# Sending part of an edge join through DRAM, centring the nodes first, and a ten-step threshold search, in a graph-and-experts kernel

**Profiler page.** How to read it: one execution, slowest core, us unless ns; L and a number is a source line. 1 busy time by engine, 2 the same in 40 slices (tenths; PEclk the granted TensorE clock), 3 DMA queues, 4 the chain that set the end, 5 groups by cost and what they waited for, 6 DMA issues and landing times. The chain is left out here.

```text
span 1426.9 us, 26585 instructions
## 1 busy us (share of the span) xinstructions
PE 1307.8 (92%) x7019; PEld 782.7 (55%) x7019; DVE 1038.0 (73%) x2533; ACT 821.0 (58%) x2049; POOL 847.4 (59%) x892
## 2 busy tenths in 40 slices
PE   6786799999999999999999999999981599999996
PEld 1473465555555555555555555555581466666653
DVE  7879599999999999999999989999877412222110
ACT  3769677777777777777777777777553011111111
POOL 5258577777777777777777777777400344444411
PEclk7699899999999999999999999999995599999998
DMA  7315133444443444444433333333533145555521
GB/s 249 164 44 164 28 114 114 124 124 127 128 124 110 126 129 125 124 126 143 126 110 111 114 112 110 109 113 113 84 135 128 59 140 164 167 165 165 166 43 18
DMA packets 66654, 172.57 MB, mean 121 GB/s; under 512 B 15016, under 2 KB 23576, under 8 KB 65975
## 3 DMA queue, kind: packets, MB, share of 16 engines
q0 software_dynamic: 44208, 105.65, 26.8%
q1 hardware_dynamic: 22398, 66.38, 13.8%
HBM read 148.64 MB, written 18.08 MB: 117 GB/s over the span
## 5 line engine op out<-in xcount | busy, mean ns | idle before, releaser
L1146 PE MATMUL PS<-prod,oneh 128*64 128x256 f32 x2052 | 470.5, 382 | 6.7 <-DVE region_s L960 3.6
L580 POOL DMA_INDIRECT recs<-rec_d,inv_i x342 | 323.9, 947 | 113.2 <-issue 68.1
L591 POOL DMA_INDIRECT gath<-table_d,recs x342 | 324.6, 949 | 106.2 <-issue 77.8
L1146 PEld LDWEIGHTS PS<-prod,oneh 128*64 128x64 f32 x2052 | 268.3, 137 | 203.8 <-issue 86.5
L723 ACT ACTIVATE oneh<-oneh,recs 128x64 f32<-128x64 f32 x1026 | 282.2, 338 | 142.1 <-DVE oneh L937 139.3
L1139 PE MATMUL PS<-prod,oneh 128*64 128x256 f32 x1368 | 355.6, 392 | 0.0
L1127 PE MATMUL PS<-wf_sb,h_t 128*128 128x512 f32 x684 | 332.1, 608 | 2.9 <-DVE h_t L923 2.9
L948 DVE TENSOR_TENSOR prod<-PS,gath 128x768 f32<-128x768 f32 x342 | 323.8, 947 | 0.0
L960 DVE TENSOR_TENSOR region_s<-region_s,PS 128x512 f32 x342 | 231.8, 678 | 15.5 <-issue 12.0
L730 ACT COPY PS<-c_rep 128x512 f32<-128x512 f32 x338 | 190.9, 584 | 85.6 <-DVE prod L948 84.9
L946 DVE TENSOR_TENSOR prod<-PS,gath 128x256 f32<-128x256 f32 x342 | 143.2, 419 | 58.4 <-DMA gath<-table_d,recs 49.2
(11 more groups left out here) (277 smaller groups left out, 1467.0 us busy)
## 6 DMA issues: line engine op xcount, KB each, us to landing
region_r<-wu SPq DMA_DIRECT2D x16, 512.0 KB, 4.3
region_r<-wd SPq DMA_DIRECT2D x16, 512.0 KB, 4.9
region_u<-wu SPq DMA_DIRECT2D x16, 512.0 KB, 4.1
region_u<-wd SPq DMA_DIRECT2D x16, 512.0 KB, 4.7
recs<-rec_d,inv_i POOLq DMA_INDIRECT x342, 2.5
gath<-table_d,recs POOLq DMA_INDIRECT x342, 3.3
region_u<-rec_in SPq DMA_DIRECT2D x1, 5168.0 KB, 15.4
rec_d<-region_u SPq DMA_DIRECT2D x1, 5168.0 KB
```

The lines of the kernel that those rows point to most:

```text
L580: nc.gpsimd.indirect_dma_start(out=recs[:, q % RING, k, :], out_offset=None, in_=rec_d, in_offset=bass.IndirectOffsetOnAxis(ap=inv_i[:, t: ...
L591: nc.gpsimd.indirect_dma_start(out=gath[:, t % GRING, :], out_offset=None, in_=table_d, in_offset=bass.IndirectOffsetOnAxis(ap=recs[:, q % ...
L1146: return nc.tensor.matmul(to, oneh[:, slot, 1 + i, :], prod[:, slot, P_Q:P_B + i + 1:1 + i, :], start=i == 0, stop=i == 2, skip_group_chec ...
```

**Old kernel.**

| | us |
|---|---|
| median of 3 runs | 1429.13 (1428.96 to 1431.19) |
| the profiled execution | 1428.74, span 1426.9 |
| PE busy | 1307.8 (92% of the span) |
| DVE, ACT, POOL busy | 1038.0, 821.0, 847.4 |
| mean granted PE clock | 0.953 |

**Reference program.**

```python
x = x + gnn(layernorm(x), src, dst, edge_attr_20, edge_weight, edge_attr_3, ...)
x = x + ffn(layernorm(x)[None], Wg, W1, b1, W2, b2)[0]
```

```python
agg = jax.ops.segment_sum(x_ij, idx_i, num_segments=n)
```

```python
S = jax.nn.softmax(x @ Wg, axis=-1)
G, I = jax.lax.top_k(jnp.swapaxes(S, 1, 2), 312)
hmid = jax.nn.gelu(einsum(ex, W1) + b1, approximate=False)
out = einsum(hmid, W2) + b2
new_x = zeros.at[batch, I].add(G[..., None] * out)
```

**Patch.** Six edits come together.

- Join: 56 of the 323 columns (48, 52, ... 268) are no longer looked up by one-hots. POOL sends their names with 56 indirect transfers of 128 x 4 bytes to a cleared list `names_d` in DRAM, at the address slot x 344 + tile; SP then loads the list, and `read_names` takes the greater of it and PE's name. POOL makes no one-hots any more. ACT starts with column 12 and takes five of nine from 120 to 229, four elsewhere.
- Order of loads: x, weights, edges. POOL does `weights` ahead of `lengths`.
- Nodes are centred only, before the transposes, which now lie ahead of all columns; the scale is applied in `evacuate_table`.
- DVE's reciprocal moves from `pick_places` to behind column 32.
- Search: ten steps of three bits, with seven levels compared at once on 125 nodes; PE adds the ten node blocks with bf16 ones. The ranking is done by bf16 matmuls on the 125 x 80 layout. The small constants go to POOL.
- Block three: the list matmuls follow each single one-hot; row transposes go chunk by chunk into four PSUM banks, and ACT shares their evacuation.

```diff
-ALONE = 24
+ALONE = 12
-LATE = 144
+LATE = 120
+LAST_BUSY = 230
+    return n >= ALONE and n % 9 in ((1, 3, 5, 7, 8) if LATE <= n < LAST_BUSY else (1, 3, 5, 7))
+SENT = slice(48, 48 + 4 * 56, 4)
+COLUMNS = [n for n in range(NCOLS) if n not in range(NCOLS)[SENT]]
+LOOKED = len(COLUMNS)
...
                 sp.dma_start(src_i, src).then_inc(s_src, 16)
-                sp.dma_start(unsorted, rec_in).then_inc(s_edges, 16)
+                for cut in CUTS:
+                    sp.dma_start(x_sb[cut], x.rearrange("(p t) h -> p t h", t=BLOCKS)[cut]).then_inc(s_x, 16)
...
                     sp.dma_start(to, of).then_inc(s_small, 16)
-                for cut in CUTS:
-                    sp.dma_start(x_sb[cut], x.rearrange("(p t) h -> p t h", t=BLOCKS)[cut]).then_inc(s_x, 16)
-                sp.wait_ge(s_null, 1)
+                sp.dma_start(unsorted, rec_in).then_inc(s_edges, 16)
+                sp.wait_ge(s_null, 2)
+                sp.dma_start(names_d.rearrange("(s t) a -> s (t a)", s=P), c_rep[:, 0:TILES].bitcast(I32)).then_inc(s_clear, 16)
...
+                sp.wait_ge(i_sent, 16 * SENDS)
+                sp.dma_start(sent_in, names_d.rearrange("(s t) a -> s (t a)", s=P)).then_inc(s_names, 16)
...
+                weights()
                 lengths()
-                weights()
                 directions()
                 constants()
-                offered_one_hots()
+                def send_names():
+                    pool.wait_ge(s_clear, 16)
+                    pool.wait_ge(s_named, 1)
+                    pool.wait_ge(i_at, 1)
+                    for m in range(SENDS):
+                        nc.gpsimd.indirect_dma_start(
+                            out=names_d, out_offset=bass.IndirectOffsetOnAxis(ap=at_i[:, m:m + 1], axis=0),
+                            in_=name_i[:, m:m + 1], in_offset=None).then_inc(i_sent, 16)
...
-                    link(nc.vector.tensor_scalar(inv_i[:, a:b], name, 1.0 - LEAST, 0.0, ALU.add, ALU.max))
+                    if a == 0:
+                        dve.wait_ge(s_names, 16)
+                    link(nc.vector.scalar_tensor_tensor(out=inv_i[:, a:b], in0=name, scalar=1.0 - LEAST, in1=sent_in[:, a:b],
+                                                        op0=ALU.add, op1=ALU.max))
...
+                    nc.vector.tensor_tensor(over, probs[:, :, :].unsqueeze(1).to_broadcast([BP, LEVELS - 1, BLOCKS, EXPERTS]),
+                                            at_each_node(levels.bitcast(F32), [BP, LEVELS - 1, BLOCKS, EXPERTS]),
+                                            ALU.is_ge).then_inc(b_cnt, 1)
...
+                        for t in range(BLOCKS):
+                            last = nc.tensor.matmul(PS[0:BP, 6, 0:(LEVELS - 1) * EXPERTS].rearrange(
+                                "p (k e) -> p k e", e=EXPERTS), ones_h, over[:, :, t, :], start=t == 0, stop=t == BLOCKS - 1)
+                        last.then_inc(b_sum, 1)
...
+                for t in range(BLOCKS - 1):
+                    nc.tensor.matmul(ranks[:, :, t + 1:, :], ident_h,
+                                     took[:, :, t:t + 1, :].to_broadcast([BP, 2, BLOCKS - 1 - t, EXPERTS]),
+                                     start=t == 0, stop=False, skip_group_check=True)
+                pe.wait_ge(g_pr, 3)
+                nc.tensor.matmul(ranks, lower_h[0:BP, 0:BP], tied[:, :, :].unsqueeze(2).to_broadcast(
+                    [BP, 2, BLOCKS, EXPERTS]), start=False, stop=False, skip_group_check=True)
+                nc.tensor.matmul(ranks[:, 1], ones_h, tied[:, 0, :].unsqueeze(1).to_broadcast([BP, BLOCKS, EXPERTS]),
+                                 start=False, stop=True, skip_group_check=True).then_inc(g_ps, 1)
...
+                def transpose_rows(c):
+                    pe.wait_ge(f_rows[c], 16)
+                    n, at = ROWS[c], ROW_AT[c]
+                    for k in range(HK):
+                        turned = nc.tensor.transpose(PS[:, TURNED[k], at:at + n], ex_rows[0:n, 0, c, k:HID:HK], ident[0:n, 0:n])
```

More of the change, by code:

```diff
@@ L54, in by_scalar @@
 def by_scalar(n):
[L55 to L64, removed]
+    return n >= ALONE and n % 9 in ((1, 3, 5, 7, 8) if LATE <= n < LAST_BUSY else (1, 3, 5, 7))
+SENT = slice(48, 48 + 4 * 56, 4)
+SENDS = len(range(NCOLS)[SENT])
+COLUMNS = [n for n in range(NCOLS) if n not in range(NCOLS)[SENT]]
+LOOKED = len(COLUMNS)
+TURNS = [n for n in range(LOOKED) if by_scalar(n)]
 BATCHES = -(-len(TURNS) // BATCH)
@@ L112 @@
 SLOTS = GROUPS * BLOCK
-SEARCH, UNROLL = 15, 5
+TURNED = (6, 7, 3, 4)
+SEARCH, UNROLL = 10, 5
+LEVELS = 8
 TOK = 6
@@ L405, in build @@
         red = sb("red", [BP, 2, BLOCKS])
[L406 to L413, removed]
+        thr = sb("thr", [BP, EXPERTS], I32)
+        cand = sb("cand", [BP, 2, LEVELS, EXPERTS], I32)
+        tied = sb("tied", [BP, 2, EXPERTS], BF16)
+        node_h = h_t[0:BP, :, :].rearrange("p a b -> p (a b)")
+        over = node_h[:, 0:(LEVELS - 1) * GE // 2].bitcast(BF16).rearrange("p (k t e) -> p k t e", k=LEVELS - 1, t=BLOCKS)
+        at_took = (LEVELS - 1) * GE // 2
+        took = node_h[:, at_took:at_took + GE].bitcast(BF16).rearrange("p (m t e) -> p m t e", m=2, t=BLOCKS)
+        ones_h, ident_h = (prod_f[0:BP, k * WIDE:(k + 1) * WIDE].bitcast(BF16)[:, 0:BP] for k in range(2))
         pos = sb("pos", [BP, EXPERTS, BLOCKS])
@@ L845, in split_places @@
                     dve.sem_inc(i_name, 1)
+                    nc.vector.scalar_tensor_tensor(out=at_i[:, :], in0=slot[:, SENT], scalar=float(TILES), in1=tile[:, SENT],
+                                                   op0=ALU.mult, op1=ALU.add).then_inc(i_at, 1)
                 def map_tiles():
@@ L1081, in _ @@
                 pe.wait_ge(s_xte, BLOCKS)
-                for j in range(ALONE + BESIDE * BLOCKS, NCOLS):
+                for j in range(ALONE + BESIDE * BLOCKS, LOOKED):
                     add_column(j)
@@ L1393, in _ @@
-                link(nc.vector.tensor_copy(pos[:, :, :], PS[0:BP, 3, 0:GE].rearrange("p (t e) -> p e t", e=EXPERTS)))
+                limit = thr[:, :].bitcast(F32).unsqueeze(1).to_broadcast([BP, BLOCKS, EXPERTS])
+                nc.vector.tensor_tensor(took[:, 0], probs[:, :, :], limit, ALU.is_gt)
+                link(nc.vector.tensor_tensor(took[:, 1], probs[:, :, :], limit, ALU.is_equal))
+                dve.sem_inc(g_pr, 1)
+                with nc.allow_low_precision(reason="counts up to ten"):
+                    link(nc.vector.tensor_reduce(tied[:, :, :], took.rearrange("p m t e -> p m e t"), AX.X, ALU.add))
@@ L1395, in _ @@
+                dve.sem_inc(g_pr, 1)
+                dve.wait_ge(g_ps, 2)
+                by_node = pos[:, :, :].rearrange("p e t -> p t e")
+                for m in (1, 0):
+                    link(nc.vector.copy_predicated(by_node, took[:, m].bitcast(mybir.dt.int16),
+                                                   PS[0:BP, 3, m * GE:(m + 1) * GE].rearrange("p (t e) -> p t e", e=EXPERTS)))
             @block.tensor
@@ L1556, in _ @@
                 act.sem_inc(f_y, 6)
+                for k in range(1, HK, 2):
+                    act.wait_ge(f_tx, k + 1)
+                    nc.scalar.copy(ex_t[:, 0, k, 0:CAP], PS[:, TURNED[k], 0:CAP]).then_inc(f_first, 1)
                 def expert(e, slot):
```

260 lines of the change are left out of this document (120 added, 140 removed).

**Outcome.** Faster: a run takes 1.9% less time than it did.

The changed kernel takes 1402.26 us (median of 8 runs, 1401.72 to 1403.9); the kernel before, run beside it, 1429.66 (1428.37 to 1431.19). Ratio 0.981, 95% interval 0.9799 to 0.9821: 27.4 us less.

| stretch | before | after | gain | forecast |
|---|---|---|---|---|
| start to the first gather | 160.18 | 142.05 | 18.1 | 16.7 |
| first gather to the node update (edge loop) | 873.73 | 872.15 | 1.6 | 0 |
| node update to the first search step | 41.77 | 39.84 | 1.9 | 2.1 |
| search | 30.42 | 29.62 | 0.8 | 1.4 |
| ranking, to the end of `pos` | 7.39 | 3.20 | 4.2 | 4.5 |

What follows compares the result with a forecast made beforehand. PE is full in loops the diff leaves alone; before them, making one-hots bounds the join. 1428.74 - 16.7 - 2.1 - 1.4 - 4.5 - 3.1 = 1400.9, as a median 1401.3 us; range 1385 to 1424, chance 0.8.

Steps and rivals of the forecast that it cites:

- the likeliest case: Whole kernel: case E, the forecast itself, a time of 1394 to 1408 us; chance 0.55.
- Step 1: Join itself: DVE's 408 one-hots at 0.22 us and ACT's batches arrive together, ending near 131.5 us against 157.7.
- Rival B: Join: DVE starves POOL's sends until 130 us, making the names 45.5 us late and the time 1463; chance 0.05.
- Step 2: Sent names: sends from 62.3 us, 1.35 each; the list's landing is last, indices at 142.4 instead of 159.1, gain 16.7.
- rival A: Sends: each costs 1.96 us like the output's accumulating write, indices 16.8 us late, time 1435; chance 0.10.
- What comes after them moves one for one: After the join: everything behind the first gathers shifts by exactly as much as the indices come earlier.
- Step 3: Ahead of the search: two copies of 80 columns and a 1.67 us stretch, of which 0.1 stays; gain 2.1 us.
- Step 5: Ranking: 2.9 us instead of 7.4, gain 4.5 us.
- Step 4: Search: ten steps of 2.85 us, matmuls 0.115 each at clock 0.50, 29.0 us instead of 30.42; gain 1.4.
- Step 6: First expert: interleaved list matmuls gain 0.8 us, row transposes by chunk 2.3, together 3.1.

Runs made afterwards that it cites:

- one_send: Changed kernel with one send instead of 56, the other 55 left out: 1397.12 us, ratio 0.9792 to the kernel before.
- silent_pool: Changed kernel without 55 of the 56 sends and without the five products of `directions`: 1397.43 us, ratio 0.9774 to the kernel before.
- pe_late: Changed kernel with PE repeating four of the seeds' 1 x 512 matmuls between join and edge loop: 1408.56 us, ratio 0.9861 to the kernel before.
- one_wait: Changed kernel where PE waits for each single one-hot only in the first expert's list, once per list in the others: 1399.57 us, ratio 0.9797.
- best_seeds_back: `best` with the matmuls of constants and seeds back behind the last column: 1387.13 us, ratio 0.9712 to the kernel before.
- best: Changed kernel plus 64 sends (12 early), larger ACT share, 128-column weights, one wait per later list, constants' and seeds' matmuls before the last 40 columns: 1392.1 us.

**Why the prediction was right, and where it was not.**

The time, 1402.3, is 1 us from the forecast of 1401.3, and the likeliest case was the one that happened. Part of that closeness is luck. The indices came at 141.1 against 142.4, but by another path than forecast: the join's own end was last, not the list. And the edge loop and `layer_one` of the first expert gave 2.3 us that were not forecast, where six lists lost 2.2.

- **Step 1, the join's own end, failed**: forecast near 131.5, measured 139.7. The failed step is "408 x 0.22 = 90 us". The count, ACT's part (done at 132.6, forecast 130) and the start of the columns (35.4) were right; the price of a one-hot was taken undisturbed. The sends take 5.0 us of DVE (`one_send`); the products and the constants take 4.8 by the timeline, though with them gone too the join ended no earlier (`silent_pool`).
- **The direction of the contention was wrong.** I added 3 us to POOL's `directions` for DVE's one-hots beside it. They took 51.60 to 57.95, 6.35 us, against 6.1 before: POOL lost almost nothing and DVE nearly all. The Trainium skill, "SBUF — State Buffer" (section "SBUF: two separate sides"), calls the shared port an exclusive lock that whichever instruction starts first keeps to its end; the row of 2.08 beside the product of 1.98 agrees that one engine stands still for the other's whole instruction. Which of the two was first these rows do not settle: DVE's row begins 0.05 us ahead of the product's. Rival B, the starving sends, did not come: 56 sends at a pitch of (134.79 - 60.44) / 55 = 1.35, so the starvation that the prediction set against the edit is not seen here.
- **Step 2, the sends**, was right in start (62.3, measured 60.44), pitch (1.35, exactly) and last send (136.6, 134.8), so rival A fell too. The chain behind it was wrong: the list landed at 139.2, not after 142, and the last wait was the join that step 1 had put at 131.5. Indices at 142.4 against 141.07.
- **"What comes after them moves one for one"** held to 1.6 us, in favour: the stream of gathers itself ran that much shorter. It hid a second condition, PE's place behind the stream, on which `pe_late` then lost 7 us.
- **Step 3**: 2.1 forecast, 1.9 measured. **Step 5**: 2.9 us, measured 3.2; the terms that it lists, with the nine matmuls beside the sum for ties, add up to 3.1.
- **Step 4, the search**: step 2.85 forecast, 2.91 measured; ten in 29.62 instead of 29.0, so the gain was 0.8 for 1.4. The matmul, guessed as half of an f32 row, came at 0.127 for 0.115, at clock 0.50 as said: a good hit for the term with the widest bounds.
- **Step 6**: 3.1 forecast, 3.3 measured for the list and the rows. What the step left out is the same edit in the other experts, in the loop "which I hold fixed": 2.2 us lost, shown by `one_wait`.
- No run takes steps 3, 5 and 6 one by one; for what they gained there are only the two traces.

**What to carry to other kernels.**

When work is moved to an idle engine, price what its new instructions do to the busy engine's durations, not only the other way round, and ask which stage is next if that engine gets faster: here removing all of the disturbance gave less than half of what the durations promised (139.7 to 135.6, not to 130.5). An edit that shortens an exposed chain once (a wait for each part) is also paid wherever the same code runs hidden behind a full engine. And look at the shape of PE's weights before its clock: three unused columns more were worth 7 us.

**What the runs showed of the hardware.**

- A DVE one-hot of 0.30 us takes 2.08 us beside a POOL product of two f32 inputs that lasts 1.98; beside indirect sends DVE loses 0.09 us a send.
- Beside DVE's one-hots a plain indirect write of 128 x 4 bytes costs POOL 1.05 us and 0.30 to the next, 1.35, near the gather's 1.25 and far from the 1.96 of the accumulating one.
- Ten bf16 matmuls of 56 columns at clock 0.50 take 1.27 us with 125 weight columns and 0.65 with 128.
- Ten waits instead of one among 30 short matmuls cost a full PE 0.35 us.
- PE's clock fell to 0.50 beside the seeds of one row by 512 columns in the changed kernel (from 142.0), but not in the kernel before and not in `best_seeds_back`, where the same eight took 3.59 us at 1.00. Where they were put among the columns (`best`) it fell too (0.50 from 130 to 140 us).
